# Attention plus routed feed-forward on one core: another order of the nine attention steps of a unit

## The diff under test

```diff
-STEPS = [[x] for x in WHOLE[0]] + [[WIDE[0], NARROW[0]]]
+STEPS = [[x] for x in WHOLE[1][0:3]] + [[x] for x in WHOLE[0]] + [[WIDE[0], NARROW[0]]]
 STEPS += [[MIDDLE[0], MIDDLE[1][:4] + (TT // 2,)]]
-STEPS += [[x] for x in WHOLE[1]] + [[WIDE[1], NARROW[1]]]
+STEPS += [[WIDE[1], NARROW[1]]] + [[x] for x in WHOLE[1][:2:-1]]
...
             nc.scalar.activation(tops[:, 5:6], tops[:, 4:5], ACT.Sqrt).then_inc(root_ok, 1)
+            nc.scalar.activation(tops[:, 14:15], tops[:, 4:5], ACT.Exp, scale=-1.0)
...
-        EVAC1, EVAC0, EVAC0_FIRST, REST, INVERT = (1, 1), (4, 0), (5, 1), (3, 1), (5, 0)
+        EVAC1, EVAC0, REST, INVERT = (1, 1), (NSTEP - 1, 1), (3, 1), (0, 1)
...
             def put_pads(n):
-                rows = slice(TT * n, TT * n + TT)
-                sp.dma_start(xs_d[rows].rearrange("(k p) c -> p k c", p=P),
-                             pad_row[:, :].unsqueeze(1).to_broadcast([P, NB, ROW])).then_inc(ready.pads, 16)
-                sp.dma_start(base_d[rows].rearrange("(k p) c -> p k c", p=P),
-                             pad_row[:, 0:C].unsqueeze(1).to_broadcast([P, NB, C])).then_inc(ready.pads, 16)
+                for dst, width in ((xs_d, ROW), (base_d, C)):
+                    if n:
+                        sp.wait_ge(ready.pads, 32)
+                        lines = dst.rearrange("(n a r) c -> n a (r c)", n=EXP_TILES, a=16)
+                        sp.dma_start(lines[n], lines[0]).then_inc(ready.pads, 16)
+                    else:
+                        sp.dma_start(dst[0:TT].rearrange("(k p) c -> p k c", p=P),
+                                     pad_row[:, 0:width].unsqueeze(1).to_broadcast([P, NB, width])).then_inc(ready.pads, 16)
...
                     move_unit(b - 1, UNITS - 1)
+                load_stacks(b, 2)
+                if before:
                     spread_sums(sp, b - 1)
-                load_stacks(b, 2)
-                if after:
-                    for n in range(EXP_TILES * b // (B - 1), EXP_TILES * (b + 1) // (B - 1)):
-                        put_pads(n)
+                pads = range(EXP_TILES * b // (B - 1), EXP_TILES * (b + 1) // (B - 1)) if after else ()
+                for n in pads[0:1]:
+                    put_pads(n)
                 move_unit(b, 0)
                 load_stacks(b, 3)
+                for n in pads[1:2]:
+                    put_pads(n)
                 move_unit(b, 1)
                 if after:
                     load_stacks(b + 1, 0)
+                for n in pads[2:]:
+                    put_pads(n)
...
-                if (s, pair) == (EVAC0 if g else EVAC0_FIRST):
+                if (s, pair) == EVAC0:
                     evacuate(b, g, 0)
...
-                if (s, pair) == INVERT and g == 0 and before:
+                if (s, pair) == INVERT and g == 1 and before:
                     invert(b - 1)
```

## What the kernel has to compute

```python
qkv = x @ W_attn.T + b_attn                       # x: 4 batches x 1024 tokens x 256
att = einsum('bhqd,bhkd->bhqk', q, k) / sqrt(16)  # 16 heads of width 16
att = att + rel_emb[bucket(distance)]             # last bucket: all distances from 128 up
att = softmax(where(causal, att, -inf))
x   = layernorm(x + (att @ v) @ W_proj.T + b_proj)
# feed-forward: a shared expert for every token, and the one of two experts
# that the gate picks; each is relu(x @ w1 + b1) @ w2 + b2
x   = layernorm(x + routed(x) + shared(x))
```

## Where the time went without the edit

| what | value |
|---|---|
| time, three runs | 871.57, 872.56 (median), 874.34 us |
| the profiled execution | 867.75 us, of which the span of the trace is 866.0 us |
| mean granted TensorE clock | 0.972 |
| PE busy | 785.4 us, 91% of the span |
| ACT busy | 547.6 us, 63% |
| DVE busy | 514.1 us, 59% |
| POOL busy | 225.1 us, 26% |

### One profiled run, no edit

The page is one execution under the profiler, slowest core; times in us unless marked ns, Lnnn a source line. Parts: engine busy times, 40 slices in busy tenths (PEclk is TensorE's granted clock), DMA queues, the critical chain, the costliest instruction groups (busy, mean ns, idle before and its releaser), DMA issues.

```text
span 866.0 us, 15324 instructions
## 1 busy us (share of the span) xinstructions
PE 785.4 (91%) x5741; PEld 557.2 (64%) x5741; DVE 514.1 (59%) x1118; ACT 547.6 (63%) x699; POOL 225.1 (26%) x178
## 2 busy tenths in 40 slices
PE   6998688988988989899599999999999999999991
PEld 4886423333333333333389999899999889999991
DVE  3566455666556856555687777785734555544552
ACT  3665389988988988899544564553355445445451
POOL 5224200002000200011245534543244222233332
PEclk8999979999999999999899999999999999999996
DMA  7799999768987996792392111111074344444300
GB/s 204 216 283 278 248 219 250 117 106 124 245 117 111 203 189 108 112 147 62 84 258 74 50 60 65 62 38 44 32 289 137 135 163 165 166 171 157 134 25 27
DMA packets 66309, 122.84 MB, mean 142 GB/s; under 512 B 8211, under 2 KB 43448, under 8 KB 63928
## 3 DMA queue, kind: packets, MB, share of 16 engines
q1 hardware_dynamic: 61432, 109.09, 52.6%
q0 software_dynamic: 4800, 12.73, 4.2%
HBM read 57.75 MB, written 40.98 MB: 114 GB/s over the span
## 4 chain that ended last, share of the span: by engine, by line
PE 69%; DVE 12%; DMA 6%; ACT 5%; issue 4%; SPq 2%; POOL 0%; POOLq 0%; DVEq 0%; ACTq 0%
PE slots L1895 21%; PE slots L1909 11%; PE o_ps L1909 10%; PE o_ps L1119 7%; DVE slots L1067 7%; PE slots L1100 7%; PE slots L679 6%; ACT probs L994 3%; DMA q_second<-guard_d 3%; PE o_ps L644 2%; DMA sums<-o_sb 2%; PE slots L1302 2%; ACT probs L996 1%; DVE o_sb L1019 1%; PE slots L625 1%
## 5 line engine op out<-in xcount | busy, mean ns | idle before, releaser
L994 ACT ACTIVATE probs<-slots 128x1024 f32<-128x1024 f32 x252 | 239.1, 1041 | 26.9 <-DVE slots L1067 26.8
L1067 DVE TENSOR_TENSOR slots<-slots,bias_t 128x512 f32<-128x512 f32 (+1 forms) x288 | 158.1, 604 | 65.6 <-PE slots L1100 59.2
L1804 DVE TENSOR_TENSOR h_lo<-h_f,h_hi 128x512 fp32r<-128x512 f32 (+1 forms) x136 | 96.4, 710 | 113.0 <-PE o_ps L1909 69.4
L1119 PE MATMUL o_ps<-probs,v_st 128*32 128x512 f32 (+3 forms) x1664 | 155.4, 474 | 0.7 <-ACT probs L994 0.7
L1633 ACT ACTIVATE h_f<-slots,b_cur 128x512 f32<-128x512 f32 (+1 forms) x72 | 47.8, 664 | 88.6 <-PE slots L1895 87.8
L1100 PE MATMUL slots<-q_first,k_st 50*128 50x512 f32 (+3 forms) x384 | 70.4, 422 | 25.0 <-ACT probs L994 14.2
L1633 ACT ACTIVATE h_f<-slots,b_c 128x512 f32<-128x512 f32 x64 | 44.0, 687 | 70.4 <-PE slots L1895 69.6
L1177 POOL TENSOR_TENSOR y_t<-y_t,rs_row 128x2048 f32<-128x2048 f32 x4 | 18.5, 4626 | 264.8 <-DMA rs_row<-rsum_d 264.8
L1100 PEld LDWEIGHTS slots<-q_first,k_st 50*128 50x128 f32 x384 | 33.0, 190 | 84.5 <-ACT probs L994 50.4
L1637 ACT ACTIVATE h_hi<-h_f 128x512 fp32r<-128x512 f32 (+1 forms) x136 | 84.3, 620 | 4.3
L1100 PE MATMUL slots<-q_second,k_st 50*128 50x512 f32 (+3 forms) x384 | 69.2, 412 | 15.7 <-ACT probs L994 10.4
(11 more groups left out here) (221 smaller groups left out, 1755.9 us busy)
## 6 DMA issues: line engine op xcount, KB each, us to landing
qk_d<-parts SPq DMA_DIRECT2D x32, 512.0 KB, 9.7
cur_hi<-experts_hi SPq DMA_DIRECT2D x9, 1024.0 KB, 4.8
cur_lo<-experts_lo SPq DMA_DIRECT2D x9, 1024.0 KB, 6.9
k_st<-qk_d SPq DMA_DIRECT2D x32, 256.0 KB
xs_d<-pad_row SPq DMA_DIRECT2D x9, 528.0 KB, 12.1
base_d<-pad_row SPq DMA_DIRECT2D x9, 512.0 KB, 12.4
xs_sb<-xs_d SPq DMA_DIRECT2D x8, 528.0 KB, 4.9
x_in<-L_attn_x SPq DMA_DIRECT2D x8, 512.0 KB, 7.8
```

The costliest lines, as they stand in the source:

```text
L994: nc.scalar.activation(dst, src, ACT.Exp).then_inc(exped, 1)
L1067: ins = dve.tensor_tensor(tile, tile, bias_t[:, h0:h0 + 2, first:first + w], ALU.add)
L1119: ins = pe.matmul(o_ps[32 * j2:32 * j2 + 2 * D, half, q:q + w], v_st[:, g, j, j2, :], probs[:, (k + j2 // 2) % PBUFS, j2 % 2, col:col + w] ...
L1804: dve.tensor_tensor(h_lo[:, n % 3, 0:w], h_f[:, q % 2, 0:w], h_hi[:, n % 3, 0:w].bitcast(F32), ALU.subtract).then_inc(hl_ok, 1)
```

## On the chip

Change in run time: -2.6%.

| | before | after |
|---|---|---|
| median (lowest to highest) | 873.45 us (871.57 to 877.43), 4 runs | 851.14 us (850.40 to 852.14), 4 runs |
| profiled execution, its span | 867.75, 866.0 us | 850.40, 848.6 us |
| ratio | | 0.9739, 95% interval 0.9703 to 0.9776 |

The forecast was 849.4. The profiled executions differ by 17.35, the medians by 22.3: the profile of before lies 5.7 under the median of these four runs, that of after 0.7 under its own.

The account below looks back on a forecast made before the run. ACT and PE were each busy nearly 90 of 100 us, neither full; ACT's gaps ended on DVE's adds. Gains 3.6 + 0.6 + 18.0 + 0.9 = 23.1 took 867.75 to 844.65, 849.4 for the runs; 8 in 10: 842 to 858.

Parts of the forecast that it names:

- The copy out of the near run: DVE's second-half copy moves from the near steps to behind far-step adds, taking 0.60 off a unit.
- M's two pairs: Two score pairs of one near step, whose exponentials on ACT wait for DVE's adds: 0.26 more late, then 0.27.
- The boundary: At each unit's start, PE's outputs wait for the previous unit's second-half copy: 0.01 a unit, at most 0.2.
- F0's outputs: PE's first outputs of a unit, written to the second-half bank; expected to just fit behind that bank's copy.
- The reciprocal: Moved later on DVE so that it no longer stalls for the sums' DMA: about 4.2 gained over three batches.
- Pads: Six pad DMAs in one place become two in each of three; the 2.0 of guard-row waits go.
- the old delay: POOL's product was taken to begin 11.6 after the reciprocal ended, as before, about 12 into the unit.
- The copy of v and POOL: Rival: the moved copy meets POOL's product, losing 3.1 in each of two units: 855.6; chance 0.10.
- The rival's condition: The copy of v meets POOL's product if the spreading of the sums is over 5 us faster.
- The start: First exponentials need only scores and a preloaded table; hole of 3.7, low clock 2.0: 3.6 gained, bounds 1.5 to 7.0.
- The slower rival: Pad copies delay row loads at eight places: a loss from 3 us each, 877.4 at 3.5; chance 0.05.
- The 4.8 added for the median: The earlier profiled execution, 867.75, lay 4.8 under its median of 872.56, so 844.65 became 849.4.

Follow-up runs that it names:

- e1: Kernel before, old step order, with only the second-half copy moved behind M's adds: 872.86 us, ratio 0.9954.
- e8: Changed kernel with the step that writes the first-half bank put ahead of the three far steps: 856.67 us, ratio 0.9802 to the kernel before.
- e10: Kernel before, old step order, with the reciprocal moved a unit later and the first unit's first-half copy to its end: 924.84 us, ratio 1.0551.
- e4: Changed kernel with the old short-piece pad DMAs, all in one heap behind the third unit's row load and the spreading: 874.04 us, ratio 0.9938.
- e6: Changed kernel with its long-line pads, all in one heap behind the third unit's row load and the spreading: 879.56 us, ratio 1.0021.
- e9: Changed kernel with the copy of v moved behind the first-half copy: 851.02 us, ratio 0.9728 to the kernel before.
- e7: Changed kernel with the first three batches' spreading of sums issued on POOL's queue instead of SP's: 856.13 us, ratio 0.9758 to the kernel before.
- e5: Changed kernel with pads written as before in 1 KB pieces, but in the three new places: 853.84 us, ratio 0.9719 to the kernel before.
- e12: Changed kernel without the exact-maxima fallback branch: 855.11 us, one run.
- e2: Changed kernel with the spreading of the sums put back ahead of the third unit's row load in SP's queue: 872.57 us, ratio 0.9964.

## Review

### Why the prediction came out, point by point

- **The copy out of the near run.** Right: 0.60 in e1. In the changed kernel M's two pairs are 0.67 and 0.27 late, forecast 0.41 + 0.26 and 0.27.
- **The boundary.** "I take 0.01" failed; it is 0.15, within its bound of 0.2: about 2.0 over 13 units. It is this wait: in the changed kernel F0's outputs start at 384.61, behind the copy of 383.77 that ends at 384.46, and in e8 the 0.15 is gone.
- **The reciprocal.** "The 4.2 go" holds for the stall; the three units were 3.99 too long. That this move has a price in the queue was not seen: with SP's list left as it was it costs 48 (e10).
- **Pads: "The 2.0 go."** Failed. 1.97 is still lost, in two units, a part of it to the collision of the next point. The pads' new places did their part, and far more than 2.0 hung on them (e4 to e6). What took the place was the store of the inverted sums, 8.2 to its landing behind a row load where it took 1.6 ahead of it; the prediction carried the old delay, on which the earlier trace rows stands, over into the new order.
- **The copy of v and POOL.** The forecast kept the delay of 11.6 between reciprocal and product; it became 20.7, and the two met a unit later than in the earlier trace rows. The rival's condition, a faster spreading, was the wrong way round; its price was 0.46 for both units by e9, where a longer wait for rows hides the rest, and not 3.1 each. In e7, where the clock fell behind it, one such collision did cost 3.2.
- **The start.** 3.65 by copies, 3.4 by exponentials, for 3.6: a hole of 3.53 for 3.7, and two gaps of 1.2 in ACT's list while the clock was low, for 2.0.
- **The slower rival.** Long lines don't hold the queue in the new places (e5). But one heap of them does (e6, no faster than before), and so does one of short pieces (e4): the mechanism, a row load behind pads, was the right one to fear, and its price is 10.3 to 10.6 a unit, not 3 to 3.5.
- **The sum.** 844.65 was forecast for the profiled execution and 850.40 came: 3.84 in the thirteen units, 1.48 ahead of the first scores, 0.55 in the last unit, less 0.14. The 4.8 added for the median hid most of that, as the median lay only 0.7 over the profile. That the number fits is in part luck: two errors of opposite sign.

### What to carry to other kernels

When compute on a path gets faster, ask first when the next loads are issued and how long they have; here the gains of e1 and e12 met a row load that had been just in time, the move in e10 made one late, and the order of the DMA queue decided whether the change was worth 22 us or nothing (e2, e4, e6). A landing time belongs to its place in the queue: do not carry it to another. And where VectorE's and POOL's work can meet, a gain of a few us may vanish far behind the place that was changed.

### What the runs showed of the hardware

- A 64 KB store landed in 1.6 where its queue had issued nothing for 4.4 (before, from 196.12 to 200.50), and was waited for 8.2 on SP's queue behind a load of 1.5 MB and 8.5 on POOL's beside it (e7).
- DVE stands 5.5 at a branch over a long body that is not taken, in the profiles of before (5.49) and after (5.47), and not at all without it (e12).
- An idle of 1.28 of PE was followed by outputs at half clock (1.93 for 1.06, granted 0.51; e7), one of 0.87 in the same place was not (granted 1.00).
